# Layer 3's mask matmuls on 32-row tiles, values in the gather's channel order, set-up in another sequence

### What does this kernel compute?

```python
def layer0(ctx, x, keep):                # attention of x over [ctx, x], 16 heads of 16; key mask; MLP 256-1024-256
    ...
def layer1(x, state):                    # RWKV block, 32 heads of 8
    ...
    def step(s, rkvw):
        r_t, k_t, v_t, w_t = rkvw
        a = k_t[..., :, None] * v_t[..., None, :]
        out = jnp.einsum('bhi,bhij->bhj', r_t, u * a + s)
        s = a + w_t[..., :, None] * s
        return (s, out)
    ...                                  # group norm, gate, out projection, feed-forward
def layer2(h, ctx, w_q, w_k, w_v, w_o, alpha):   # one-head cross attention
    ...
    return h + alpha * delta
def layer3(h, ctx, mask):                # 32 query heads of 8, 8 key heads
    ...
    scores = jnp.einsum('bkgld,bksd->bkgls', q, k) * scale
    scores = scores + mask[:, :, None, :, :]     # (64, 1, 64, 64): one 64 x 64 mask per sequence
    attn = jax.nn.softmax(scores, axis=-1)
    ...                                  # out projection, residual, layer norm
```

### What does the change do?

The mask of layer 3 is held in four groups of 32 partitions instead of two of 64, each with both halves of the queries. In `max1` a mask matmul takes 32 rows and 32 columns of the array instead of 64 rows and 128 columns, four times as many of them; in `exp1` it takes 32 rows and 64 columns and moves 128 elements instead of 64 rows and 256 elements, twice as many. The value projection's weights are permuted on the host, so that `cv` has the channel order of the gather: the matmul with `perm` goes, and `cv` is added by VectorE in `oturn`, in place of ScalarE's copy. The weight products of layer 2 move behind the first tile's `max0`, the copies out to VectorE's `max0` and `norm0` of tile 0, and `rows` is loaded earlier. `ORDER` is another string.

```diff
-ORDER = "AABAACBABCCBACACCBBABCBAACBAACABCBBBABBBCCBBBCACBBCABBBCBBAABCBCABBBBCBBACBCACBCCB"
+ORDER = "AABAABCBBACBCCCBCBBCBCBBBBCABBBBBACBCACCBAAABCAACABBBACAABBBBCCABBBBCBBACCABCCACBB"
...
-        m3 = sb("m3", [P, NB, S])
+        m3 = sb("m3", [P, NB, 2, S])
...
-                for d in range(2):
-                    sp.dma_start(m3[64 * d:64 * d + 64, :, :], amask_d[bass.ds(t * NB, NB), :, :].rearrange("b q k -> q b k")).then_inc(ld_3, 16)
+                for g in range(4):
+                    sp.dma_start(m3[32 * g:32 * g + 32, :, :, :], amask_d[bass.ds(t * NB, NB), :, :].rearrange("b (h x) k -> x b h k", h=2)).then_inc(ld_3, 16)
...
-                    src = vS[2 * jp + i::J, m, :].unsqueeze(1).broadcast_to([HT, J, NT])
+                    j = 2 * jp + i
+                    at = 32 * (j % 4) + HT * (j // 4)
+                    src = vS[at:at + HT, m, :].unsqueeze(1).broadcast_to([HT, J, NT])
...
+            sp.dma_start(rows[:, :, :], rows_d.unsqueeze(0).broadcast_to([P, len(ROWS), C])).then_inc(ld_rows, 16)
             load_x(0, a1, ld_x1)
             load_x(0, xB[0], ld_x4[0])
             sp.dma_start(ptC[:, 0:nn], nat_d).then_inc(ld_nat, 16)
-            sp.dma_start(rows[:, :, :], rows_d.unsqueeze(0).broadcast_to([P, len(ROWS), C])).then_inc(ld_rows, 16)
...
-                        for r in BY_HALF:
-                            last = into(ps[r][:, 256 * i:256 * i + 256].rearrange("p (v s) -> p v s", v=4), w("dup")[half(r), :],
-                                        m3[half(r), b, :].unsqueeze(1).broadcast_to([64, 4, S]), False, i == 1)
+                        for g in range(4):
+                            for r in range(4):
+                                last = into(ps[r][group(g), 256 * i:256 * i + 256].rearrange("p (v s) -> p v s", v=4), w("eye")[group(r), :],
+                                            m3[group(r), b, g % 2, :].unsqueeze(1).broadcast_to([32, 4, S]), False, i == 1)
...
-                        for j in range(2):
-                            for r in BY_HALF:
-                                into(ps[r][j * S:(j + 1) * S, 256 * i:256 * i + 256].rearrange("p (v s) -> p v s", v=2),
-                                     m3[half(r), 2 * p + i, :], w("dup")[half(r), :].unsqueeze(1).broadcast_to([64, 2, P]), False, False)
+                        for q in range(2):
+                            for j in range(2):
+                                for r in range(4):
+                                    to = ps[r][j * S:(j + 1) * S, 256 * i:256 * i + 256].rearrange("p (v s) -> p v s", v=4)[:, :, 32 * q:32 * q + 32]
+                                    into(to, m3[group(r), 2 * p + i, q, :], w("eye")[group(r), :].unsqueeze(1).broadcast_to([32, 4, 32]), False, False)
...
-                if a == 1:
-                    last = into(out[:, 0:NT], w("perm"), cv[:, m, :], False, True)
...
+            def fold_weights():                      # TensorE, in part_a at turn0 of tile 0
+                nat = ptC[:, 0:nn].rearrange("p (m k n) -> p m k n", m=4, k=2)
+                pe.wait_ge(ld_nat, 16)
+                pe.wait_ge(set_b, 1)
...
-            pe.wait_ge(set_m, 1)                     # TensorE, before the first stage
             pe.wait_ge(set_pool, 2)
             pe.wait_ge(set_dve, 5)
             run(pe, stage)
...
-                elif name == "oturn":                # ScalarE
-                    act.wait_ge(rd_ps, t * 4 + 2 * i + 2)
-                    A(oT[:, i, :], (b4, b5)[i][:, 0:NT], ACT.Copy).then_inc(ot_sb, 1)
...
+                elif name == "oturn":                # VectorE
+                    dve.wait_ge(rd_ps, t * 4 + 2 * i + 2)
+                    dve.wait_ge(cv_ok, t + 1)
+                    V.tensor_tensor(oT[:, i, :], (b4, b5)[i][:, 0:NT], cv[:, i, :], ALU.add).then_inc(ot_sb, 1)
...
-            dve.wait_ge(ld_wb, 16)                   # VectorE, before the first stage; now in fold_weights
-            for k in range(2):
-                last = V.tensor_scalar(w("blk", k), w("blk", k), vec("u", k), None, ALU.mult)
-            last.then_inc(set_dve, 1)
-            dve.wait_ge(set_pe, 1)
-            V.tensor_scalar(flat(m_qk[:, :, :]), b4[:, :], 1.0 / 16.0, None, ALU.mult)
-            V.tensor_scalar(flat(m_vo[:, :, :]), b5[:, :], vec("alpha"), None, ALU.mult)
-            dve.wait_ge(ld_rows, 16)
...
```

More of the change, by code:

```diff
@@ L30 @@
 WEIGHTS_A = [("ident", P), ("q0", 2 * C), ("k0", 2 * C), ("v0", 2 * C), ("o0", 2 * C), ("vec", 64), ("fv", 2 * C), ("ones0", 48), ("ones3", 64), ("pick", 32),
-             ("top", P), ("dup", P), ("o3", 2 * C)]
+             ("top", P), ("eye", 32), ("o3", 2 * C)]
 WEIGHTS_B = [("w1", 2 * HID), ("w2", 8 * C),
@@ L36 @@
              ("q3", 2 * C), ("k3", 2 * P), ("v3", 2 * 64),
-             ("sumh", 2 * 2 * HT), ("blk", 2 * P), ("perm", P)]
+             ("sumh", 2 * 2 * HT), ("blk", 2 * P)]
 NAT = [("l2q", 2 * C), ("l2k", 2 * C), ("l2v", 2 * C), ("l2o", 2 * C)]
@@ L389, in group @@
                 return slice(32 * r, 32 * r + 32)
-            def half(r):
-                return slice(64 * (r // 2), 64 * (r // 2) + 64)
             def into(out, lhs, rhs, first, last):
                 return mm(out, lhs, rhs, start=first, stop=last, skip_group_check=True)
-            BY_HALF = (0, 2, 1, 3)
             def max_scores(layer, p):
@@ L491, in gather @@
                     for i in range(2):
-                        last = into(out[group(2 * c + i), 0:NT], w("sumh")[:, 32 * a:32 * a + 32], ab[2 * a + c][:, i, :, 0:S], a == 0, False)
-                if a == 1:
-                    last = into(out[:, 0:NT], w("perm"), cv[:, m, :], False, True)
+                        last = into(out[group(2 * c + i), 0:NT], w("sumh")[:, 32 * a:32 * a + 32], ab[2 * a + c][:, i, :, 0:S], a == 0, a == 1)
                 last.then_inc(rd_ps, 1)
@@ L505, in mix @@
                 last.then_inc(m2_ps, 1)
+            def fold_weights():
+                nat = ptC[:, 0:nn].rearrange("p (m k n) -> p m k n", m=4, k=2)
+                pe.wait_ge(ld_nat, 16)
+                pe.wait_ge(set_b, 1)
+                for m in range(2):
+                    for k in range(2):
+                        mm(kn(b4)[:, m, :], nat[:, 1, k, m * P:(m + 1) * P], nat[:, 0, k, :], start=(k == 0), stop=(k == 1))
+                    for k in range(2):
+                        last = mm(kn(b5)[:, m, :], nat[:, 2, k, m * P:(m + 1) * P], nat[:, 3, k, :], start=(k == 0), stop=(k == 1))
+                last.then_inc(set_pe, 1)
             def part_a(name, i, t):
@@ L511, in part_a @@
                         pe.wait_ge(*spare(k))
+                if t == 0 and name == "turn0":
+                    fold_weights()
                 if name == "q0":
@@ L591, in part_b @@
                         pe.wait_ge(x1_ok, t)
+                    else:
+                        pe.wait_ge(set_m, 1)
                     for k in range(2):
@@ L648, in part_b @@
                         pe.wait_ge(pk_sb, t * 6 + 6)
-                    if i == 1:
+                    if i == 2:
                         pe.wait_ge(cv_ok, t + 1)
@@ L774, in stage @@
                         do(name, i, t)
-            nat = ptC[:, 0:nn].rearrange("p (m k n) -> p m k n", m=4, k=2)
-            pe.wait_ge(ld_nat, 16)
-            for m in range(2):
-                for k in range(2):
[L780 to L783, removed]
             pe.wait_ge(ld_w, 16)
             for k in range(2):
-                mm(kn(ps[3])[:, 0, :], vec("vb0", k).broadcast_to([P, P]), w("o0", k), start=(k == 0), stop=(k == 1))
+                mm(kn(b4)[:, 0, :], vec("vb0", k).broadcast_to([P, P]), w("o0", k), start=(k == 0), stop=(k == 1))
             for k in range(2):
-                last = mm(kn(ps[3])[:, 1, :], vec("vb3").broadcast_to([P, P]), w("o3", k), start=(k == 0), stop=(k == 1))
+                last = mm(kn(b4)[:, 1, :], vec("vb3").broadcast_to([P, P]), w("o3", k), start=(k == 0), stop=(k == 1))
             last.then_inc(set_pe, 1)
-            pe.wait_ge(set_m, 1)
             pe.wait_ge(set_pool, 2)
@@ L1022, in stage @@
                 elif name == "l2k":
-                    pool.wait_ge(ld_3, t * 32 + 32)
-                    G.tensor_scalar(m3[:, :, :], m3[:, :, :], LEAST, None, ALU.max).then_inc(m3_ok, 1)
+                    pool.wait_ge(ld_3, t * 64 + 64)
+                    G.tensor_scalar(m3[:, :, :, :], m3[:, :, :, :], LEAST, None, ALU.max).then_inc(m3_ok, 1)
                 elif name == "l2o":
@@ L1106, in inverse_root, with fold_rows, fold_weights @@
                     chain(n, k + 4 + 3 * s, V.scalar_tensor_tensor(y, t, 1.5, y, ALU.add, ALU.mult))
+            def fold_rows():
+                dve.wait_ge(ld_rows, 16)
+                dve.wait_ge(set_pe, 1)
+                V.tensor_tensor(rows[:, ROWS.index("out_b"), :], rows[:, ROWS.index("out_b"), :], kn(b4)[:, 0, :], ALU.add)
+                V.tensor_tensor(rows[:, ROWS.index("bo"), :], rows[:, ROWS.index("bo"), :], kn(b4)[:, 1, :], ALU.add).then_inc(set_b, 1)
```

(30 more changed lines are left out.)

### Where does the old version spend its time?

One profiled execution on the slowest core, in us unless ns is written; L12 is line 12 of the kernel. 1 busy time (PEld: TensorE's weight loads), 2 busy tenths in 40 slices (PEclk: granted clock), 3 DMA queues, 4 the chain that ended last, 5 costly groups with the idle time before them and its releaser, 6 DMA issues.

```text
span 1759.5 us, 43483 instructions
## 1 busy us (share of the span) xinstructions
PE 1585.7 (90%) x18936; PEld 1180.5 (67%) x18936; DVE 1105.4 (63%) x1926; ACT 613.3 (35%) x1329; POOL 500.5 (28%) x492
## 2 busy tenths in 40 slices
PE   4687999999999999999999999999999999997765
PEld 3564777767777777777676776777777777765543
DVE  1246567665767776565766766576777656574732
ACT  1232343434234343433334343423434343331211
POOL 1023333323233332323233332323333232323310
PEclk8799999999999999999999999999999999998978
DMA  6002020201102020201102020100202020010100
GB/s 262 10 4 54 10 68 17 71 17 47 29 17 68 17 71 16 65 17 28 53 17 68 17 71 16 51 25 17 68 16 71 16 65 19 19 40 12 46 7 7
DMA packets 65533, 70.89 MB, mean 40 GB/s; under 512 B 19776, under 2 KB 54592, under 8 KB 64960
## 3 DMA queue, kind: packets, MB, share of 16 engines
q1 hardware_dynamic: 65344, 68.11, 13.3%
HBM read 30.33 MB, written 4.19 MB: 20 GB/s over the span
## 4 chain that ended last, share of the span: by engine, by line
PE 64%; DVE 21%; POOL 5%; issue 4%; ACT 3%; DMA 2%; SPq 0%; DVEq 0%; POOLq 0%; ACTq 0%
PE pw L396 27%; PE pw L377 8%; PE pw L371 8%; PE pw L583 6%; PE pw L577 5%; DVE mx L1054 5%; DVE ab L1180 2%; DVE tB L1093 2%; PE pw L689 2%; PE pw L382 2%; DVE ab L1176 1%; PE pw L504 1%; POOL ab L1013 1%; DVE ptC L1227 1%; DMA wb<-in_wb 1%
## 5 line engine op out<-in xcount | busy, mean ns | idle before, releaser
L1013 POOL TENSOR_TENSOR ab<-ab,kvrg 128x512 f32<-128x512 f32 x128 | 174.9, 1366 | 277.5 <-DVE ab L1180 277.5
L1180 DVE TENSOR_TENSOR_SCAN ab<-wS,ab 128x260 f32<-128x260 f32 x256 | 221.1, 904 | 5.9 <-ACT ab L908 1.5
L1054 DVE TENSOR_REDUCE mx<-pw 128x16 f32<-128x1024 f32 (+1 forms) x128 | 149.9, 1210 | 32.1 <-PE pw L396 31.8
L1006 POOL TENSOR_TENSOR big<-big,xaB 128x512 f32<-128x512 f32 x80 | 95.5, 1210 | 182.0 <-DVE big L1158 182.0
L371 PE MATMUL pw<-big,wb 128*128 128x256 f32 x512 | 127.8, 393 | 0.0
L577 PE MATMUL pw<-tA,wb 128*128 128x256 f32 x512 | 123.4, 391 | 0.7 <-DVE tA L1129 0.7
L583 PE MATMUL pw<-wb,ptA 128*128 128x256 f32 x512 | 118.6, 385 | 0.0
L862 ACT ACTIVATE ptA<-pw,wa 128x256 f32<-128x256 f32 x128 | 53.8, 471 | 165.6 <-PE pw L577 165.5
L371 PEld LDWEIGHTS pw<-big,wb 128*128 128x128 f32 x512 | 93.2, 192 | 23.2 <-issue 11.8
L577 PEld LDWEIGHTS pw<-tA,wb 128*128 128x128 f32 x512 | 95.9, 195 | 18.7 <-issue 5.5
L583 PEld LDWEIGHTS pw<-wb,ptA 128*128 128x128 f32 x512 | 94.8, 190 | 16.9 <-issue 5.2
(11 more groups left out here) (215 smaller groups left out, 3227.7 us busy)
## 6 DMA issues: line engine op xcount, KB each, us to landing
big<-kvrg SPq DMA_DIRECT2D x256, 128.0 KB, 2.4
hT<-in_h SPq DMA_DIRECT2D x16, 512.0 KB, 4.3
wb<-in_wb SPq DMA_DIRECT2D x1, 5120.0 KB, 23.6
a<-in_x SPq DMA_DIRECT2D x16, 256.0 KB, 3.1
xB<-in_x SPq DMA_DIRECT2D x16, 256.0 KB, 2.8
result<-c SPq DMA_DIRECT2D x16, 256.0 KB, 2.0
m<-in_mask SPq DMA_DIRECT2D x16, 128.0 KB, 2.5
m<-in_amask SPq DMA_DIRECT2D x32, 64.0 KB, 2.4
```

Source lines behind the costliest of these rows:

```text
L1006: G.tensor_tensor(v, v, xaB[:, :, :, 1:S + 1].rearrange("p k b s -> p (k b) s"), ALU.add).then_inc(xm_ok, 1)
L1013: G.tensor_tensor(ab[i % 4][:, :, :, 0:S], st[i % 2][:, :, :, 0:S], r, ALU.mult).then_inc(pd_ok, 1)
L1054: V.tensor_reduce(mx[:, 2 * j:2 * j + 2, g * p:g * p + g], pw[:, 2 * j:2 * j + 2, :].rearrange("p r (g s) -> p r g s", g=g), AXX, ALU.max) ...
L1180: last = V.tensor_tensor_scan(st[i % 2][:, j, :, :].rearrange("p b s -> p (b s)"), wS[:, i // 4, :, :].rearrange("p b s -> p (b s)"), ab[i ...
```

### What were the times without the change?

| what | value |
|---|---|
| median of 3 runs | 1760.15 us |
| the profiled execution, its span in the trace | 1761.26 us, 1759.5 us |
| TensorE matmul busy | 1585.7 us (90%), 18936 instructions |
| TensorE weight load busy | 1180.5 us (67%) |
| VectorE busy | 1105.4 us (63%) |
| ScalarE busy | 613.3 us (35%) |
| GpSimd busy | 500.5 us (28%) |
| the chain that ended last | TensorE 64%, VectorE 21%, GpSimd 5%, issue 4% |
| granted TensorE clock, mean over the span | 0.969 |

### Did it help?

The edit saved 2.8% of the run time.

The changed kernel takes 1709.71 us (median of 4 runs, 1704.6 to 1713.05) against 1758.54 us for the kernel before in the same comparison: ratio 0.9719, 95% interval 0.9683 to 0.9755, some 50 us less. The forecast was 1675 us, 85 us under the kernel before.

A forecast was written before the change was run, and what follows sets the result against it. The prediction took TensorE to bound the kernel where the change acts. From 1760 us it subtracted 55 (mask), 22 (`perm`) and 20 (set-up), giving 1663, then allowed about 12 us: 1675 us, range 1645 to 1715 us.

The forecast's parts named there:

- TensorE bounds the kernel, so matmul time that goes comes back: Steady stretch: TensorE busy 191.36 of 200 us, VectorE 136.15; removed matmul time returns unless VectorE's order takes over.
- The mask's term: Mask matmuls of `max1` and `exp1` in layer 3: 132.5 us falls to some 38.6 us each, removing about 55 us.
- The prediction's rival: Mask of `max1`: only four matmuls overlap, some 150 us; VectorE's queue eats the rest, near 1785 us; chance of slower 0.04.
- The set-up's term: Kernel start: first projection begins at about 11 us, TensorE's first tile having waited until 32.34 us; about 20 us saved.
- The step that failed: Value path: the `perm` matmul goes whole, 22.4 us; against it about 12 us for VectorE's additions and the new order.
- the risk: VectorE's queue: 32 extra additions wait there for the gather; counted within the allowance of about 12 us.

### Why was the prediction right in direction and too hopeful in size?

**The main cause.** The gain comes from the mask matmuls and the set-up alone. With the masks alone changed the kernel took 1718.0 us against 1760.4 us; with masks and set-up 1701.15 us. The other two parts, the additions on VectorE in place of the `perm` matmul and the new stage order, together give about 9 us back: 1709.71 us for the whole change. The ratio intervals (0.9636 to 0.9678 and 0.9683 to 0.9755) just miss each other, so the sign is shown and the size is rough.

**The sum, term by term.** The forecast took 85 us off: 55 for the mask, 22 for `perm`, 20 for the set-up, less 12 allowed for VectorE's additions and the new order. Measured were 42 for the mask and 17 for the set-up, while `perm`, the additions and the order together lost 9: some 50 us. The time lies inside the forecast's range of 1645 to 1715 us, 5 us from its upper end. The range was wide enough for two terms that were off the same way; it does not show that the steps were right.

**TensorE bounds the kernel, so matmul time that goes comes back: right for the masks.** The period of a tile, from one store to the next, fell by 2.59 us (100.46 to 97.87) with the masks alone. A pass of `exp1`'s mask got 1.00 us shorter and one of `max1`'s 0.51 us, as the lines below show, two of each per tile, 3.0 us in all: most of it arrived.

**The mask's term, 55 us: right mechanism, too large, 42 us measured.** The forecast gave the 32 by 32 form of `max1` the same price per instruction as the 32 by 64 form that existed already. These are the passes of `max1`'s and `exp1`'s mask, each with what follows it, in the kernel before and then in the kernel after (start us, us, engine, line, instruction):

```profile
543.41 2.00 PE L396 MATMUL pw<-m,wa 64*128 64x256 f32 x16
545.34 1.99 PE L577 MATMUL pw<-tA,wb 128*128 128x256 f32 x8
...
557.65 2.01 PE L396 MATMUL pw<-wa,m 64*64 64x256 f32 x32
559.59 1.21 PE L396 MATMUL pw<-mT,wa 32*64 32x128 f32 x64
```

```profile
523.73 1.49 PE L395 MATMUL pw<-m,wa 32*32 32x256 f32 x64
525.15 3.72 PE L589 MATMUL pw<-tA,wb 128*128 128x256 f32 x16
...
531.39 1.19 PE L395 MATMUL pw<-wa,m 32*64 32x128 f32 x63
532.31 0.27 PE L395 MATMUL pw<-mT,wa 32*64 32x128 f32 x1
```

From its start to the start of what follows, a pass of `max1`'s mask goes from 1.93 to 1.42 us and one of `exp1`'s from 1.94 to some 0.94 us. The new form of `max1` starts an instruction every 18 ns (1.49 us less the 0.37 us that one of them lasts, over 63 steps), that of `exp1` every 15 ns. A full-array matmul of 256 elements comes every 222 ns, worked out in the same way from sixteen in 3.72 us, so the 32 by 32 form overlaps some 12.5 times and not 16. The rest is a pause that the forecast did not have. The full-array matmul behind a pass of `max1` starts 0.30 us after the last one of the pass, while behind `exp1`'s pass matmuls of the same tile shape follow at once. In the kernel before, such a pause stood behind `exp1`'s mask too, 0.31 us; so part of what `exp1` gained is that its mask and the matmuls behind it now have one shape. The Trainium skill, page "TensorE: Matmul & The Clock Gate", section "Measured speedup vs the span model", gives 10.6 for sixteen tiles of 32 by 32. The trace here is near it, 12.5 by the starts alone and 10.0 with the pause counted in. The prediction's rival, that only four overlap and the mask of `max1` gets dearer, is excluded.

**The set-up's term, 20 us: right.** The forecast was that the first projection need not wait for VectorE's set-up and the large weights. It started at 11.69 instead of 32.34 us. Adding the set-up to the masks moved the first store by 22.5 us in the profiled runs, and the medians by 16.9 us. The set-up alone on the kernel before was not measured.

**The step that failed: that `perm`'s 22.4 us go whole, and that VectorE's additions and the new order cost at most some 12 us.** The forecast named the risk, that the 32 additions wait in VectorE's queue, but gave it, the thinner pipeline and the order 12 us together, about what 32 additions of 0.41 us last. What an addition costs is its place, not its length. `oturn`, in which TensorE transposes the recurrence's output, needs the addition first, and VectorE works its stream in order. With the old order, masks and set-up changed, putting the addition on VectorE raised the time from 1701.15 to 1788.14 us: in a stretch where VectorE was busy for 12.46 of 12.60 us, the addition ran 7 us after its sums had left TensorE, behind a scan and a pair of reductions that took 2.32 us. TensorE was idle for 4.69 us, and its granted clock fell to half before the wait was over: the next sixteen matmuls took 6.25 us against 3.72. Between 263 and 1540 us the waits for the addition came to 66.3 us, in twelve tiles, and the clock fell in each of them. The DMA copies of the values changed with the same edit, but VectorE waited for one of them only once, 0.6 us. The Trainium skill, page "TensorE: Matmul & The Clock Gate", section "Architectural detail: the array is 16× 32×32, not 1× 128×128", calls VectorE and ScalarE strictly first in, first out. The trace here agrees: the addition stood those 7 us behind what was ahead of it.

**The new order is the remedy for that, and has a price of its own.** With the addition on VectorE it brings 1788.14 down to 1709.71 us. With the copy left on ScalarE it costs 43 us (1701.15 to 1743.84), and 38 us on the kernel before (1760.4 to 1798.16), with TensorE waiting 30.5 to 31.7 us for ScalarE's copy between 263 and 1540 us, against 6.2 us with the old order. So neither part is good or bad alone. Judged one at a time from the kernel before, the order would have looked like a pure loss.

**What is left of the price in the whole change.** In each tile TensorE waits 1.30 us for VectorE's copy of `zturn`, the transposed input of layer 0's MLP, which stands behind the reductions of `max1`. In 7 of the 13 tiles the clock falls to half there (eight matmuls in 3.50 us against 1.97), while it stood at 1.00 in the steady stretch before. The seven periods with such a fall are 99.0 to 101.0 us long, the six others 97.4 to 98.1 us, which is about the 97.87 us of the kernel with masks and set-up alone: what the steady part loses against that kernel goes with the lower clock. Moving that copy in front of the reductions cut its wait from 17.0 to 2.2 us over thirteen tiles, and the wait for `oturn`'s addition rose from 7.1 to 20.7 us: the time stayed at 1709.82 us. The clock still fell in 6 tiles. So the wait belongs to VectorE's stream between `zturn` and `oturn`, not to one instruction in it. Whether a third order would do better with the addition on VectorE was not tried.

### What carries over to other kernels?

A small instruction moved off the bottleneck engine is priced by when its new engine comes to it, not by its length: look at what stands ahead of it in that in-order stream and at who waits behind it, also where the new engine is idle for a third of the time overall. A schedule and the engine that an operation sits on must be changed and judged together; here each of the two alone lost 38 to 87 us, and both together lost about 9. Before you price a new array form by an existing one, ask how many of its pieces overlap and whether what follows has the same tile shape: 64 instructions of the smaller form took 1.42 us against 0.94.

### What did the runs show of the hardware?

- In passes of 64, float32 matmuls of 32 by 32 on 256 elements started every 18 ns, those of 32 by 64 on 128 elements every 15 ns, though both hold the array equally long by area.
- A change of tile shape cost a pause. Behind a matmul of 256 elements the first one of another shape started 0.30 to 0.31 us later, behind one of 128 elements 0.20 us later. Between full-array matmuls of 256 elements in one shape the step was 0.22 us, and from one 32 by 64 pass to the next under 0.02 us. The profile's groups show no idle time there, since the pause lies inside the modelled length of the last matmul (0.37 us).
- The lower clock came without any long wait. In the changed kernel waits of 0.84 and 1.30 us lie 1.2 us apart, with transposes and sums between, and the clock fell in the second. The granted clock by stretches of 2 us there:

```profile
516.00:518.00 2.00, 1.20 (x12) 0.57 (x12) 1.93 (x3) 1.27 (x5) 0.03 (x1) 1.00 0.14 30
518.00:520.00 2.00, 0.78 (x2) 0.72 (x3) 1.97 (x4) 1.21 (x1) 0.00 (x0) 0.73 0.28 101
520.00:522.00 2.00, 2.00 (x6) 1.55 (x6) 1.97 (x4) 0.00 (x0) 0.93 (x1) 0.50 0.45 62
522.00:524.00 2.00, 2.00 (x41) 1.24 (x50) 1.76 (x2) 0.84 (x2) 0.77 (x2) 0.92 0.55 77
```

  TensorE is at 1.2 GHz, the lower level, from 520 to 522 us and back near 2.4 GHz soon after. It fell in 7 of the 13 tiles, though the waits are alike in all of them (0.88 and 1.31 us in one where it stayed at 1.00), so the two waits alone do not decide it.
- The value copies read 16 neighbouring partitions after the change and every eighth partition before. Their landing went from 2.4 to 3.7 us, and the share of the DMA engines' time that the queue's packets took is 22.8%, against 15.1% with the values alone undone (70.09 and 70.16 MB). The Trainium skill, page "SBUF — State Buffer", section "Door 1: The DMA port swizzle", lets DMA bandwidth hang on how many ports the partitions reach; by its table 16 neighbours reach 4 ports and every eighth partition 8. The runs agree in direction. No wait in the profile shows that it cost time here.
